# Moving the remainder half of a context split from VectorE to GpSimd

### What does this kernel compute?

```python
# x (8, 56, 512), ctx_4096 (8, 1500, 512), all float32
# layer 0
Q = x @ Wq.T + bq;  K = ctx @ Wk.T + bk;  V = ctx @ Wv.T + bv     # 32 heads of 16
attn = softmax(where(mask, Q K^T / 4, -inf)) V
x = layernorm(x + attn @ Wo.T + bo) * ln_g + ln_b
# layer 1
Q = (layernorm(x) * gamma + beta) @ Wq1.T;  K = V = ctx
x = x + (softmax(Q K^T / 4) V) @ Wo1.T
```

### What does the change do?

The subtraction that makes `xt_lo` is issued by GpSimd in place of VectorE, with the same operands, the same wait and the same semaphore. In GpSimd's program it stands where the plan has "split": behind the additions of the group.

```diff
--- before.py
+++ after.py
@@ -960,11 +960,6 @@
                                                scalar=cols[:, 1, ct:ct + 1], in1=key_hi[:, ct % 2, t].bitcast(F32),
                                                op0=ALU.add, op1=ALU.subtract).then_inc(s_free_key, 1)
 
-            def split_lo(b, n):
-                k, t = piece(n)
-                dve.wait_ge(s_split_hi, split_done(b, n + 1))
-                nc.vector.tensor_tensor(xt_lo[:, k, t], xt_lo[:, k, t].bitcast(F32), xt_hi[:, k, t].bitcast(F32), ALU.subtract).then_inc(s_split_lo, 1)
-
             def take_max(u, r):
 
                 layer, ct, b = UNITS[u]
@@ -1117,7 +1112,6 @@
                 add.then_inc(s_free_dve, 1)
 
             step = Steps(dve, s_dve)
-            pieces = 0
             for u in range(NU):
                 b = banks.batch(u)
                 r = 0
@@ -1133,9 +1127,6 @@
                             keys = []
                         if x == "sum":
                             divide(u - 1, step)
-                        elif x == "split":
-                            split_lo(pieces // PIECES + 1, pieces % PIECES)
-                            pieces += 1
                         elif x == "q0":
                             queries0(UNITS[u][2] + 1)
                         elif x == "centre":
@@ -1184,6 +1175,11 @@
             pool.wait_ge(s_xin, 16)
             nc.gpsimd.tensor_tensor(x_all, x_all, resid[:, :].unsqueeze(1).to_broadcast([PW, KT, H]), ALU.add).then_inc(s_xbo, 1)
 
+            def split_lo(b, n):
+                k, t = piece(n)
+                pool.wait_ge(s_split_hi, split_done(b, n + 1))
+                nc.gpsimd.tensor_tensor(xt_lo[:, k, t], xt_lo[:, k, t].bitcast(F32), xt_hi[:, k, t].bitcast(F32), ALU.subtract).then_inc(s_split_lo, 1)
+
             def add_up(u, g, h):
 
                 n = u * TU + g * RG + h
@@ -1198,6 +1194,7 @@
                     first = acc[0:TP, h, :]
                 nc.gpsimd.tensor_tensor(acc[0:TP, h, :], first, probs[0:TP, n % RING * W:(n % RING + 1) * W], ALU.add).then_inc(s_acc, 1)
 
+            pieces = 0
             for u in range(NU):
                 for g in range(G):
                     if g == 0 and u and AFTER[u][0][0] != "spread":
@@ -1214,6 +1211,9 @@
                             if g == 0 and u and AFTER[u][0][0] == "spread":
                                 for h in range(RG):
                                     add_up(u - 1, G - 1 - TAIL, h)
+                        elif x == "split":
+                            split_lo(pieces // PIECES + 1, pieces % PIECES)
+                            pieces += 1
                         elif x == "weigh" and 1 <= g < G - 1 - TAIL:
                             for h in range(RG):
                                 add_up(u, g, h)
```

### What does the profiler show before the change?

One profiled execution on the slowest core, in us unless ns is written; L12 is line 12 of the kernel. 1 busy time (PEld: TensorE's weight loads), 2 busy tenths in 40 slices (PEclk: granted clock), 3 DMA queues, 4 the chain that ended last, 5 costly groups with the idle time before them and its releaser, 6 DMA issues.

```text
span 1544.4 us, 42586 instructions
## 1 busy us (share of the span) xinstructions
PE 1486.3 (96%) x18048; PEld 1148.9 (74%) x18048; DVE 908.1 (59%) x2292; ACT 585.4 (38%) x1194; POOL 680.4 (44%) x662
## 2 busy tenths in 40 slices
PE   5998999999999999999999999999999999999897
PEld 3776777877787777777777777777777877787775
DVE  4255535677356763568536783568636686366663
ACT  3233313443244433444334442344334443343233
POOL 0234223563346532465335552456325563356464
PEclk9999889999999999999999999999999999999798
DMA  9644431335413552145702556134711456012220
GB/s 338 235 149 164 170 113 70 115 127 196 169 62 115 193 210 101 61 145 181 268 27 90 172 196 222 52 115 141 240 54 61 145 166 228 1 62 83 93 79 25
DMA packets 117289, 209.66 MB, mean 136 GB/s; under 512 B 9724, under 2 KB 90492, under 8 KB 116508
## 3 DMA queue, kind: packets, MB, share of 16 engines
q1 hardware_dynamic: 116988, 206.60, 39.2%
q10 hardware_dynamic: 112, 0.34, 0.1%
HBM read 153.96 MB, written 76.57 MB: 149 GB/s over the span
## 4 chain that ended last, share of the span: by engine, by line
PE 90%; DVE 5%; DMA 3%; issue 1%; ACT 1%; POOL 0%; POOLq 0%; SPq 0%; ACTq 0%; DVEq 0%
PE sc_ps L741 23%; PE job_ps L664 18%; PE job_ps L677 18%; PE pv_ps L762 12%; PE max_ps L701 11%; PE job_ps L777 4%; PE job_ps L807 2%; PE job_ps L789 2%; DVE max_ps L979 2%; DVE xt_lo L966 1%; DMA wk_lo<-weights 1%; DMA weights<-in_Wk0T_dram 1%; DMA weights<-in_Wv0T_dram 1%; PE job_ps L707 0%; DVE norm L1087 0%
## 5 line engine op out<-in xcount | busy, mean ns | idle before, releaser
L979 DVE CUSTOM_DVE_ANT_0 max_ps<-max_ps,bias_row 112x500 f32<-112x500 f32 x768 | 506.9, 701 | 346.6 <-PE max_ps L701 345.8
L935 ACT ACTIVATE probs<-sc_ps 125x448 f32<-125x448 f32 x768 | 380.5, 542 | 414.5 <-PE sc_ps L741 378.1
L1199 POOL TENSOR_TENSOR acc<-acc,probs 125x448 f32<-125x448 f32 x384 | 442.7, 1178 | 124.1 <-ACT probs L935 124.1
L1199 POOL TENSOR_TENSOR acc<-probs 125x448 f32<-125x448 f32 x128 | 147.3, 1171 | 369.8 <-ACT probs L935 369.8
L741 PE MATMUL sc_ps<-max_rows,max_keys 64*125 64x224 f32 x1536 | 230.3, 272 | 2.0 <-DVE max_rows L991 1.5
L762 PE MATMUL pv_ps<-probs,vals 125*32 125x112 f32 x6144 | 230.1, 267 | 1.7 <-issue 1.1
L741 PEld LDWEIGHTS sc_ps<-max_rows,max_keys 64*125 64x125 f32 x1536 | 175.8, 188 | 6.4 <-issue 2.2
L677 PE MATMUL job_ps<-wv_hi,xt_hi 128*125 128x512 f32 x384 | 162.9, 424 | 8.7 <-ACT vals L890 5.5
L762 PEld LDWEIGHTS pv_ps<-probs,vals 125*32 125x32 f32 x6144 | 135.9, 110 | 46.7 <-issue 2.9
L664 PE MATMUL job_ps<-xt_hi,wk_hi 128*128 128x500 f32 x384 | 158.9, 414 | 4.2 <-DVE xt_lo L966 4.2
L875 ACT ACTIVATE key_hi<-job_ps,cols 128x500 fp32r<-128x500 f32 x96 | 65.1, 678 | 247.1 <-PE job_ps L664 189.8
(11 more groups left out here) (92 smaller groups left out, 2372.3 us busy)
## 6 DMA issues: line engine op xcount, KB each, us to landing
vals<-in_ctx_dram SPq DMA_DIRECT2D x32, 750.0 KB
context_turned<-in_ctxT_dram SPq DMA_DIRECT2D x7, 3000.0 KB, 17.2
mem_hi<-context_hi SPq DMA_DIRECT2D x28, 750.0 KB, 6.7
xt_lo<-context_turned SPq DMA_DIRECT2D x21, 1000.0 KB, 5.2
context_hi<-xt_hi SPq DMA_DIRECT2D x21, 1000.0 KB, 4.2
context_lo<-xt_lo SPq DMA_DIRECT2D x21, 1000.0 KB, 7.7
mem_lo<-context_lo SPq DMA_DIRECT2D x27, 750.0 KB, 4.5
wo<-in_Wo0T_dram SPq DMA_DIRECT2D x8, 1024.0 KB, 8.1
```

Source lines behind the costliest of these rows:

```text
L935: nc.scalar.activation(tile_of(n).rearrange("p j c -> p (j c)"), sc_ps[n % SC][0:TP, 0:W], ACT.Exp).then_inc(s_exp, 1)
L979: nc.vector.tensor_tensor_reduce(out=bank, in0=bank, in1=bias_row[:, layer, c * CW:(c + 1) * CW], scale=1.0, scalar=FLOOR, op0=ALU.add, op ...
L1199: nc.gpsimd.tensor_tensor(acc[0:TP, h, :], first, probs[0:TP, n % RING * W:(n % RING + 1) * W], ALU.add).then_inc(s_acc, 1)
```

### How long did it take before?

| what | value |
|---|---|
| median of 3 runs | 1543.79 us |
| the profiled execution: its time, its span | 1546.18 us, 1544.4 us |
| TensorE matmul busy | 1486.3 us (96%) |
| VectorE busy | 908.1 us (59%) |
| ScalarE busy | 585.4 us (38%) |
| GpSimd (POOL) busy | 680.4 us (44%) |
| mean granted TensorE clock | 0.976 |
| `xt_lo` subtraction on VectorE, 84 times | 667 / 957 / 1633 ns least, median, most |
| `acc` addition on GpSimd, 125x448, 384 times | 1119 / 1150 / 1602 ns |
| TensorE (L664) waiting for `xt_lo` (L966) | 4.2 us in 6 waits, longest 0.7 us |
| TensorE (L707) waiting for `max_cols` (L983) | 15.0 us in 8 waits |
| ScalarE (`probs`) waiting for GpSimd's `acc` | 36.2 us in 45 waits |

### Faster or slower?

The edit cost 1.4% of the run time.

The kernel takes 1565.7 us (median of 4 runs, 1563.5 to 1566.4) against 1543.7 us before: 22 us more, a ratio of 1.0139 with a 95% interval from 1.0123 to 1.0155. That is above the forecast range of 1545 to 1558 us. Three of all the runs told of here (2558, 1945 and 1614 us) were far slower than the others of their kernel; the medians count them, the ratios and intervals do not.

The account below looks back on a forecast made before the run. TensorE was taken as the bound, busy 96% of the span where the change acts. Late pieces of 7.4 and 3 us, less gains of 1 and 2 us, gave +7.4 us: 1551 us, between 1545 and 1558.

Parts of the forecast that it names:

- The direction: Whole kernel: slower by over 0.2% with a chance of 0.78, within 0.2% 0.14, faster 0.08.
- both places where this wait matters: The key projection at 745.95 (7.4 us in 6 contexts) and the value projection at 712.95 (3 us in six).
- The last two pieces before the third key projection: Key projection at 745.95: two pieces take 2.5 us on GpSimd, start moves 1.24 us in 6 contexts, 7.4 us.
- The sum: Whole kernel: late pieces 7.4 + 3, less gains 1 and 2, gives +7.4 us, or 1551 us.
- The fourth piece before the value projection: Value projection at 712.95: GpSimd ends the fourth piece at 713.43, 0.5 us too late, six times, 3 us.
- The gains of an emptier VectorE: First context 1 us net; elsewhere less mutual slowing of subtractions and additions and earlier maxima, about 2 us in all.
- The way to a faster kernel: VectorE's queue holds TensorE in short groups, late pieces cost half: about 1536 us; chance of faster 0.08.
- the strongest rival: Posed in the experiments: GpSimd's 105 us more work delays additions, then exponentials and scores; 1558 us or more with nobody waiting.

### Why was the prediction wrong?

Each context is split in 12 pieces, and TensorE's first key or value projection of a third of it waits for four of them. The direction and both places where this wait matters were foreseen, the size was not: 7 us forecast, 22 us measured. The main cause of the slowdown is that TensorE stands still for a few pieces that GpSimd finishes late, and behind some of these stands runs at half clock for a while. With every subtraction on GpSimd but no projection waiting for one, the kernel took 1539.7 us in place of 1565.7; with the four late pieces of each context (the third, fourth, eleventh and twelfth) put back on VectorE it took 1544.3 us, the time of before.

- **The last two pieces before the third key projection: right.** Forecast: 2.5 us on GpSimd in place of 1.28 us on VectorE, 1.24 us later in 6 contexts, 7.4 us. Measured: 2.46 us for the two, waits of 11.6 us in place of 4.2 us, so 7.4 us.
- **The sum took TensorE's speed as given: this is the step that failed most.** It counted the wait and left the matmuls behind it at their old length. Behind a stand of 1.93 us the 12 matmuls of the key projection took 4.54 us at a granted clock of 0.62 in four of six contexts, and 2.99 us at 1.00 in the other two. At 1.55 us each that is 6.2 us. The kernel with only the last two pieces on GpSimd, which has these waits and no others of the change, lost 12.3 us, where the waits alone account for 7.3 us.
- **The fourth piece before the value projection: seen, but mis-sized.** Forecast 0.5 us in each of 6 contexts, 3 us; measured waits of 8.3 us, 1.52 to 1.55 us in five contexts and 0.59 us in one. GpSimd's side was as forecast (7.1 us from the first addition to the fourth piece, 7.0 expected). The mistake was in when TensorE comes: the prediction took it from one context in which TensorE itself had stood 0.56 us shortly before, and that is the context with the short wait. There the projection starts 6.5 us behind GpSimd's first addition; in another context of the kernel before it is 893.67 - 887.67 = 6.0 us. In the changed kernel TensorE is there still earlier, 903.34 - 1.54 - 896.19 = 5.6 us behind the addition. From the timeline of GpSimd and the chain of waits of before, then from the timelines of GpSimd and TensorE after (start, us, what, and in brackets the idle before it):

```profile
887.67 2.25 POOL L1199 TENSOR_TENSOR acc<-probs 125x448 f32<-125x448 f32 x2 [4.03 <-ACT probs L935]
```

```profile
710.21 0.56 issue
...
893.67 2.94 PE job_ps L677 x12
```

```profile
896.19 2.25 POOL L1195 TENSOR_TENSOR acc<-probs 125x448 f32<-125x448 f32 x2 [2.83 <-ACT probs L935]
```

```profile
903.34 0.50 PE L677 MATMUL job_ps<-wv_hi,xt_hi 128*125 128x512 f32 x1 [1.54 <-POOL xt_lo L1181]
```

- **The gains of an emptier VectorE: larger than forecast in the repeated contexts, none in the first.** Forecast 3 us: 2 us spread over the kernel, and 1 us in the first context because its chain runs through VectorE's subtractions. The work is cut into 64 units, each with a reciprocal on VectorE. Counted from one unit's reciprocal to the next one's, with nobody waiting the two short units of a context take 18.5 and 15.15 us in place of 19.06 and 15.35, about 0.75 us a context, 4.4 us in six; TensorE's longer waits for additions are already inside this. In the first context the unit that holds the 2.82 us of subtractions takes 24.1 us before, 24.6 us in the changed kernel and 24.7 us with nobody waiting, but 24.1 us with only the last two pieces moved: no gain, rather 0.6 us lost. The chain there had only changed engines. It ran through VectorE; in the changed kernel it runs through GpSimd's piece, its spreading of the queries and its additions, for which TensorE waits 0.5 us (start, us, what):

```profile
152.71 1.23 POOL xt_lo L1181
153.95 0.52 POOL blk_hi L1166
154.47 0.52 POOL blk_lo L1167
154.99 2.20 POOL acc L1195 x2
157.18 0.14 issue
157.32 1.72 PE job_ps L777 x32
```

Two smaller slips changed nothing in the outcome. The slowest subtraction on VectorE took 1.63 us, not 1.55 us. The way to a faster kernel, gains of 1 us in two units of each context and 4 us in the first against half the cost of the late pieces, gives about 1533 us by its own terms (1 us in each of the two units, in six contexts) and not 1536 us; measured, its gains were 0.75 us a context and none in the first.

The terms: 7.4 + 8.3 + 6.2 - 4.4 = 17.5 us; the two profiled spans are 19.5 us apart, the medians 22 us. The rest is not assigned to the change, because single executions differ at other places by as much. Between 124 and 132 us, ahead of the first moved subtraction, both kernels stand 1.62 us for VectorE's maxima; the changed one then ran at a clock of 0.50 and the one of before at 1.00. The unit there took 26.3 us against 23.2 us. This 3.1 us is not shown to be a fixed cost of the change: the kernel with two thirds of the subtractions on GpSimd took 24.7 us there, the one with a sixth 26.2 us. In the other direction, one unit of the kernel before took 22.5 us where the same unit of three later contexts takes 19.1 us, with 1.66 us of it an idle of TensorE for which the profile names no cause. The stand, of before and after:

```profile
124.69 0.29 PE L707 MATMUL job_ps<-ident_r,max_cols 112*128 112x112 f32 x1 [1.62 <-DVE max_cols L983]
```

```profile
125.46 0.29 PE L707 MATMUL job_ps<-ident_r,max_cols 112*128 112x112 f32 x1 [1.62 <-DVE max_cols L978]
```

The windows behind it, of before and after (window, its length, busy us of PE, PEld, DVE, ACT and POOL with their instructions, granted clock, DMA share, GB/s):

```profile
126.00:128.00 2.00, 2.00 (x26) 1.51 (x15) 0.00 (x0) 0.98 (x2) 0.00 (x0) 1.00 0.00 0
128.00:132.00 4.00, 4.00 (x69) 3.15 (x71) 1.54 (x2) 1.29 (x4) 0.00 (x0) 1.00 0.27 37
```

```profile
126.00:128.00 2.00, 2.00 (x28) 1.58 (x26) 0.18 (x1) 0.00 (x0) 0.13 (x1) 0.50 0.07 17
128.00:132.00 4.00, 4.00 (x16) 3.10 (x13) 0.00 (x0) 0.98 (x2) 0.00 (x0) 0.50 0.00 0
```

That the load on GpSimd costs time by itself, through later additions, was the strongest rival. As the main cause it fell: with 766.6 us of work on GpSimd and nobody waiting for the subtractions, the kernel was 0.3% faster than before. It is not nothing, though. TensorE's waits for additions grew from 0.8 us (once) to 3.3 us (8 times) in the changed kernel, a cost that the forecast did not have.

### What carries over to other kernels?

Moving work to an idle but slower engine is decided by the few pieces that somebody needs at once, far more than by the load: eight of twelve pieces could move here at no cost and no gain, four cost 22 us. Compare, piece by piece, when the result is ready with when its reader arrives, and take the reader's arrival from several repetitions, since one of them may hold a stall of its own. Where a chain runs through the work that is moved, look for what the other engine does next on the same chain; the move may only lead the chain through that engine. Where a move makes TensorE stand longer, allow for slow matmuls behind the stand as well as for the wait; here they came to 6.2 us beside 7.4 us of added wait at the same place.

### What did the runs show of the hardware?

The clock fell behind some waits and not behind others of the same length. The third key projection of the six contexts, in four kernels that hold real subtractions:

| TensorE's wait before it | projections | at clock 1.00, 2.97 to 3.01 us | at clock 0.62 to 0.64, 4.40 to 4.55 us |
|---|---|---|---|
| 0.70 to 0.71 us | 12 (before; eight pieces moved) | 12 | 0 |
| 1.92 to 1.93 us | 12 (all moved; last two moved) | 5 | 7 |

Equal waits elsewhere did not settle it either. Behind the five value projections' waits of 1.52 to 1.55 us the clock stayed at 1.00; behind the wait of 1.62 us at 124.69 us of the kernel before it stayed at 1.00, and behind the same wait of the changed kernel it was 0.50.

Within a slow projection single matmuls of the same shape took 617 to 620 ns, and about 390 ns once the clock was back: granted clock 0.50 and 1.00, that is 1.2 and 2.4 GHz. The Trainium skill, "TensorE: Matmul & The Clock Gate", Part 1, lists these two levels as the states that one will see. It also says that the gate's timing does not start with the kernel, so that the number of slow matmuls varies from run to run. That 7 of 12 equal waits were followed by slow matmuls and 5 were not fits this; no run here shows the gate's timing itself. It came as a surprise that waits of 1.92 to 1.93 us were followed by it at all.

GpSimd takes 1258 ns (median) for a subtraction of 128x500 where VectorE's shortest is 667 ns, 1.9 times as much. The Trainium skill, "GPSIMD Engine Reference", section 3.1, gives 1.96 for an addition of two float32 inputs of 2048 elements; with 1.9 this trace agrees. The same page, section 1, says that GpSimd shares its SBUF interfaces with VectorE and that the two contend when VectorE's instruction has two inputs in SBUF. The traces agree: VectorE's subtractions took up to 1633 ns before, and GpSimd's longest addition went from 1602 ns to 1308 ns when they left VectorE.
